# A fused gate and spectral mixer on eight cores: one table load, one residual add, one projection and two evictions moved

## The chip, the cores and the metric

The kernel runs on the 8 cores of one Trainium2 chip. Each core computes one image of the batch of eight, with the same program and the same constants, and no core speaks to another. The metric is the device time of the slowest core in microseconds (us), as the median of repeated runs. Each core has five engines with a queue of instructions of their own: TensorE (PE; its weight loads are listed apart as PEld), VectorE (DVE), ScalarE (ACT), GpSimd (POOL) and SyncE (SP), which issues most DMA transfers. Engines wait for each other only through semaphores that the code names. SBUF is the working memory, and PSUM the eight banks (bank0 to bank7) that TensorE writes its products to.

## The reference

Two layers follow each other on an input of 8 images of 64 by 64 pixels and 16 channels.

```
# layer 0: an oriented pool and a gate
h      = relu(conv3x3(x, w3, b3))
theta  = pi * sigmoid(conv1x1(h, w1, b1))
tan    = oriented_pool(x,  cos(theta), sin(theta))    # 9 bilinear samples along the direction
nor    = oriented_pool(x, -sin(theta), cos(theta))    # 9 across it
r      = relu(conv1x1(concat(tan, nor), wr, br))
w      = sigmoid(conv1x1(r, we, be))
x2     = (w[..., :16] + w[..., 16:]) * x
...
# layer 1: a spectral block and a convolutional block, both with a residual
h  = layernorm(x2) @ w_te + b_te
F  = fft2(h)                                          # over the image
fc = gelu(concat(real(F), imag(F)) @ w_fc + b_fc)
x1 = x2 + real(ifft2(fc)) @ w_tp + b_tp
h2 = layernorm(x1) @ w_fe + b_fe
d  = gelu(depthwise3x3(h2, w_dw) + b_dw)
y  = x1 + d @ w_fp + b_fp
```

## The kernel before

The order of work is written out by hand, engine by engine, in one block of code for each queue; there is no scheduler. A semaphore such as `kept_sb` counts finished pieces, and `wait_ge` holds an engine's queue until the count is there. The stages touched by the change, in order of time:

**The turned tiles (from about 13 us).** The oriented pool needs 19 shifted copies of a projected image. TensorE makes each in two steps, `from_tangent(s)` and `from_normal(s - 1)`, into a bank of the list `TURNED_BANKS = [7, 4, 0, 5, 6, 7, 0, ...]`; tile s runs its tangent half beside the normal half of tile s - 1, and tile s is complete when its normal half is. A bank can be written again when the tile before in it has been read. ScalarE reads the first 12 of them out to SBUF: `keep(s)` (L589 to L592, an eviction of 128x512). Tile 5 takes the bank of tile 0 and so waits for one eviction; tile 6 takes bank0, that of tile 2, and waits for three. Between the evictions ScalarE also makes the "distances" `far(n)` (L585 to L587), of which VectorE makes weights ("hats", L738); `far(3)` and `far(4)` write to a bank from which VectorE must first have read the first hat (`hats_made`).

**The gate and the first normalisation (from about 45 us).** VectorE multiplies the gate with the image in two halves of 32 columns each: L831 adds the two gates from SBUF, L833 multiplies the sum (`sq`, SBUF) with the image (`img`, SBUF) and gives `x2`. GpSimd adds a bias to it (L545 to L548) and so makes `x2b`, from SBUF to SBUF, also in two halves; TensorE adds `x2b` to the output banks with an identity (`residual`, L1070), as far as the queue allows beside the normalisation. VectorE sums `x2` (L836), TensorE turns the sums into means, and VectorE subtracts them (L847).

**The spectral block (from about 53 us).** Each of its products goes to PSUM and is read out by ScalarE and VectorE side by side. After the last Gelu (L659) TensorE makes `Z` in bank5 and bank6. Its evictions (`Z_out`, L399 to L402) are eight: VectorE reads the lower 64 partitions of each bank in two pieces, ScalarE the upper 64 in two. Then TensorE makes `P` from all of `Z`, in two parts, and P's first part is read by both engines (P_out, L391) before TensorE can use it. ScalarE's functions need a table for each family; a dummy activation on one column (`touch`) has it loaded ahead of its use: L649 for Gelu, L660 for the reciprocal root of the second normalisation.

**The last stage (from about 73 us).** Five pieces of the image (`PIECES`) pass through `convolved(i)` on TensorE, a Gelu on ScalarE (L683), `project(i)` on TensorE (L1206), which waits for that Gelu, and `y_out(i)`, the eviction with a bias: pieces 0, 1, 2 and 4 on VectorE in this order, piece 3 on ScalarE. Pieces 0 to 2 have 256 columns, pieces 3 and 4 have 128. SP stores the result in three transfers (L445, L447, L450): the first when pieces 0 and 1 are out, the second when piece 2 is, and the third when pieces 3 and 4 are. The projections of pieces 0 and 2 use the lower half of TensorE's columns, those of 1 and 3 the upper half.

Of the kernel before, what the change touches and what calls it, by code (L numbers as in the profile page):

```python
# [8 lines left out]
ALU = mybir.AluOpType  # L9
ACT = mybir.ActivationFunctionType  # L10
# [3 lines left out]
H, W, C = 64, 64, 16  # L14
HID, KR, GATE = 32, 8, 32
P = 128
CH = C // 2
# [31 lines left out]
KEPT = 12  # L49
# [215 lines left out]
def oriented_mixer(nc, win_in, img_in, zeros_in, edges_in, front_in, place_in, turn_in, late_in, masks_in, spec_in, out,  # L265
                   front_at, place_at, turn_at, late_at, masks_at, spec_at):
    with ExitStack() as ctx:
        def sb(name, *shape):
            return ctx.enter_context(nc.sbuf_tensor(name, list(shape), F32))
# [3 lines left out]
        def S(name):  # L273
            if name not in sems:
                sems[name] = ctx.enter_context(nc.semaphore(name))
            return sems[name]
# [5 lines left out]
        def K(name):  # L282
            for at, tile in ((front_at, front_sb), (place_at, place_sb), (turn_at, turn_sb), (late_at, late_sb), (masks_at, masks_sb), (spec_at, spec_sb)):
                if name in at:
                    r, c, n = at[name]
                    return tile[0:r, c:c + n]
            raise KeyError(name)
# [31 lines left out]
        x2 = sb("x2", P, W, CH)  # L319
# [13 lines left out]
        x2b = spare[:, 0:512].rearrange("p (c x) -> p c x", c=CH)  # L333
# [10 lines left out]
        touch, clock_zeros, eps = sb("touch", P, 1), sb("clock_zeros", P, P), sb("eps", P, 1)  # L344
# [48 lines left out]
        def results(eng, copy, e, name, out):  # L393

            for b in range(2):
                eng.wait_ge(S(f"{name}_ps"), b + 1)
                out(copy, b, e).then_inc(S(f"{name}_sb{e}"), 1)

        def Z_out(copy, q, kxh, ri):  # L399

            dst = Z[64 * ri:64 * ri + 64, :, kxh, 16 * q:16 * q + 16].rearrange("p c (n i) -> p n c i", i=2)
            return copy(dst, Z_ps[q][64 * kxh:64 * kxh + 64, :].rearrange("p (n r c i) -> p n r c i", n=8, r=2, i=2)[:, :, ri])  # L402
# [51 lines left out]
        def _(pl):  # L454
# [87 lines left out]
            pl.tensor_tensor(mixw[:, :, :], mix[:, :].unsqueeze(1).to_broadcast([P, 4, 2 * HID]),  # L542
                             K("kx_mask").unsqueeze(2).to_broadcast([P, 4, 2 * HID]), ALU.mult).then_inc(S("mixw_made"), 1)

            for h in range(2):  # L545
                half = slice(32 * h, 32 * h + 32)
                pl.wait_ge(S("x2_made"), h + 1)
                pl.tensor_tensor(x2b[:, :, half].rearrange("p c x -> p x c"), x2[:, half, :], K("b_tp").unsqueeze(1).to_broadcast([P, W // 2, CH]), ALU.add).then_inc(S("x2b_made"), 1)  # L548

        @block.scalar  # L550
        def _(act):
# [33 lines left out]
            def far(n):  # L585

                act.activation(far_ps[n], tab[:, :, n - 1:, :], ACT.Abs, bias=minus(n)).then_inc(S("far_made"), 1)  # L587

            def keep(s):  # L589

                act.wait_ge(S("turned_ps"), s + 1)
                copy(kept[:, s, :], turned_ps[s][:, :]).then_inc(S("kept_sb"), 1)  # L592
# [3 lines left out]
            def side_far(j0, j1):  # L596

                for j in range(j0, j1):
                    ins = act.activation(side_h[:, T + j, :], along, ACT.Abs, bias=minus(j))
                ins.then_inc(S("side_far"), 1)  # L600

            far(1)
            far(2)
            keep(0)
            act.wait_ge(S("hats_made"), 1)
            far(3)
            far(4)
            for s in range(1, KEPT):
                keep(s)
                if s == SIDE_FROM:  # L610
                    act.wait_ge(S("side_t_made"), 1)
                if s >= SIDE_FROM:
                    side_far(s - SIDE_FROM - T, s - SIDE_FROM - T + 1)
# [42 lines left out]
            for q in range(2):  # L656
                for n, h in enumerate((1, 0)):
                    act.wait_ge(S("G_ps"), 2 * q + n + 1)
                    act.activation(G[:, q, h, :], G_ps[q][h][:, :], ACT.Gelu, bias=K("b_fc")).then_inc(S("G_sb"), 1)  # L659
            act.activation(touch[:, :], clock_zeros[:, 0:1], ACT.Abs_reciprocal_sqrt, bias=1.0)  # L660
            for q in range(2):
                act.wait_ge(S("Z_ps"), q + 1)
                for ri in range(2):
                    Z_out(copy, q, 1, ri).then_inc(S("Z_sb1"), 1)
            results(act, copy, 0, "P", P_out)
            piece = [slice(16 * p, 16 * p + 16) for p in range(2)]
            for p in range(2):
# [241 lines left out]
        def _(pe):  # L909
# [172 lines left out]
            mm(ln_ps[0], K("half_mean"), st[:, 0, :]).then_inc(S("ln0_ps"), 1)  # L1082
            keep_clock(KEEP_NORM[1], bank[5])
            pe.wait_ge(S("dcrow_sb"), 1)
            pe.wait_ge(S("x2b_made"), 2)
            residual(0, range(0, 4))
            pe.wait_ge(S("ln0_square_sum"), 2)
            mm(root_ps, K("half_mean"), st[:, 2, :]).then_inc(S("root_ps"), 1)
# [110 lines left out]
            def convolved(i):  # L1199

                at, col, pair, n, _, _, _ = PIECES[i]
                for a in range(2):
                    ins = mm(bank[at][:, col:col + PER_PAIR * n], cw[:, a, :, :].rearrange("k o c -> k (o c)"), zT[:, pair:pair + n, :, a:a + SQUARES].rearrange("k s r j -> k (s r) j"), False, a == 1)
                ins.then_inc(S("d_ps"), 1)

            def project(i):  # L1206

                _, _, pair, n, at, row, col = PIECES[i]
                pe.wait_ge(S("dd_sb"), i + 1)
                mm(bank[at][row:row + 64, col:col + PER_PAIR * n], K("fp"), dd[:, PER_PAIR * pair:PER_PAIR * (pair + n)], False, True).then_inc(S("f_ps"), 1)  # L1210
# [15 lines left out]
            convolved(2)  # L1226
            project(0)
            project(1)
            pe.wait_ge(S("zT_late"), 2)
            convolved(3)  # L1230
            convolved(4)
            project(2)
            project(3)
            pe.wait_ge(S("y_sb0"), 2)
            project(4)
# [20 lines left out]
```

## Time and profile before

| | |
|---|---|
| median of 3 runs | 87.51 us (87.25 to 87.53) |
| the profiled execution | 87.25 us, of which 85.5 us are the span of its slowest core (core 4) |
| spans of the eight cores | 84.4 to 85.5 us |
| busy share of the span | PE 90%, PEld 61%, DVE 54%, ACT 45%, POOL 33% |
| chain that ended last | PE 69%, DVE 9%, ACT 9%, DMA 5%, issue 3% |

The span runs from the first to the last instruction of a core; the 1.75 us between span and time lie around it. The chain that ended last is the list of instructions followed back from the end, at each step to what released the instruction. An engine's busy share says little here, since the stages have different limits: TensorE is also kept busy with products of zeros that nobody reads (`keep_clock`), and its matmuls are pipelined, so that their records overlap.

### The profile page before, as it was taken

Reading aid. Unit: us, or ns where it says so; the run is one execution under the profiler, and the core shown is the slowest. Engines: PE = TensorE matmul, PEld = TensorE weight load, DVE = VectorE, ACT = ScalarE, POOL = GpSimd, SP = SyncE. Lnnn points to the kernel's source line nnn. Section 1 sums busy time; section 2 is a strip of 40 time slices with the busy share of each in tenths; the row PEclk is TensorE's granted clock in tenths of the full one; section 3 lists DMA queues with packets and bytes.
Section 4 is the critical chain, followed back from the end, with each engine's and each line's share of the span. In section 5 each row is a group of like instructions: output and inputs, shape, how many; then the busy total and the mean of one; then the engine's idle time right before and its main releaser. Section 6 shows DMA issues by size and latency. Waiting matters only on the chain.

```text
span 85.5 us, 2269 instructions; the slowest of 8 cores (84.4 to 85.5 us)
## 1 busy us (share of the span) xinstructions
PE 77.0 (90%) x950; PEld 51.9 (61%) x950; DVE 46.3 (54%) x120; ACT 38.8 (45%) x84; POOL 27.9 (33%) x52
## 2 busy tenths in 40 slices
PE   5998999999999999999999689997993999899940
PEld 5964975535563523334576578995392969677610
DVE  0000597799999999992014877564052157603440
ACT  4202138496799404001046638254799146831320
POOL 7100069978996499906500700000000000000000
PEclk9999999999999999999999999999999999999998
DMA  0997840250000000000000000000000000000012
GB/s 10 244 132 235 279 178 6 32 87 0 0 12 0 0 0 0 8 0 0 0 0 0 0 4 12 0 0 0 8 0 0 8 0 0 8 0 0 0 61 61
DMA packets 2437, 2.96 MB, mean 35 GB/s; under 512 B 1181, under 2 KB 1693, under 8 KB 2427
## 3 DMA queue, kind: packets, MB, share of 16 engines
q1 hardware_dynamic: 2283, 2.73, 13.0%
q8 instruction: 7, 0.11, 0.6%
q10 hardware_dynamic: 144, 0.09, 0.5%
q14 instruction: 3, 0.02, 0.1%
HBM read 2.54 MB, written 0.28 MB: 33 GB/s over the span
## 4 chain that ended last, share of the span: by engine, by line
PE 69%; DVE 9%; ACT 9%; DMA 5%; issue 3%; DVEq 1%; SPq 0%; ACTq 0%
PE bank L910 68%; DMA win<-in_win 5%; ACT prod L552 3%; DVE x L833 2%; ACT L660 2%; ACT prod L659 1%; DVE kept L831 1%; DVE st L890 1%; DVE st L852 1%; DVE st L836 1%; PE bank L1117 1%; ACT prod L636 1%; ACT hid L560 1%; DVE prod L411 1%; DVE kept L886 1%
## 5 line engine op out<-in xcount | busy, mean ns | idle before, releaser
L910 PE MATMUL bank<-near_diff,turn_c 64*64 64x512 f32 x60 | 16.6, 595 | 0.0
L910 PE MATMUL bank<-near_sum,turn_c 64*64 64x512 f32 x60 | 16.6, 594 | 0.0
L910 PE MATMUL bank<-clock_zeros 128*128 128x128 f32 x74 | 13.0, 328 | 1.0 <-DVE clock_zeros L696 1.0
L910 PEld LDWEIGHTS bank<-clock_zeros 128*128 128x128 f32 x74 | 11.0, 229 | 2.6 <-issue 1.2
L910 PEld LDWEIGHTS bank<-near_sum,turn_c 64*64 64x64 f32 x60 | 6.4, 132 | 6.5 <-issue 4.8
L910 PE MATMUL bank<-prod,place_c 128*64 128x512 f32 x40 | 9.2, 600 | 0.0
L552 ACT ACTIVATE prod<-bank 128x256 f32<-128x256 f32 (+1 forms) x14 | 5.7, 414 | 6.4 <-PE bank L910 4.3
L810 DVE TENSOR_TENSOR prod<-kept,bank 128x512 f32<-128x512 f32 x12 | 7.8, 677 | 0.0
L910 PE MATMUL bank<-near_sum,place_c 64*64 64x512 f32 x16 | 7.4, 602 | 0.1
L552 ACT ACTIVATE kept<-bank 128x512 f32<-128x512 f32 x12 | 6.8, 594 | 1.4 <-PE bank L910 1.4
L910 PE MATMUL bank<-projp,turn_c 64*64 64x512 f32 x16 | 7.3, 605 | 0.0
L910 PE MATMUL bank<-spec_c,prod 128*64 128x64 f32 (+1 forms) x192 | 5.5, 222 | 1.4 <-ACT prod L552 1.4
L910 PEld LDWEIGHTS bank<-near_diff,turn_c 64*64 64x64 f32 x60 | 6.5, 132 | 0.0
L910 PEld LDWEIGHTS bank<-spec_c,prod 128*64 128x64 f32 (+1 forms) x192 | 5.2, 128 | 1.7 <-issue 1.6
L910 PEld LDWEIGHTS bank<-prod,place_c 128*64 128x64 f32 x40 | 2.6, 136 | 4.9 <-issue 4.0
L910 PE MATMUL bank<-zT,cw 128*128 128x256 f32 (+1 forms) x20 | 4.5, 357 | 0.1
L910 PE MATMUL bank<-spec_c,kept 128*64 128x32 f32 (+1 forms) x96 | 4.6, 241 | 0.0
L476 POOL TENSOR_TENSOR near_sum<-projp 128x512 f32<-128x512 f32 x1 | 1.3, 1260 | 8.9 <-ACT projp L552 8.9
L910 PEld LDWEIGHTS bank<-spec_c,kept 128*64 128x64 f32 x96 | 4.0, 137 | 0.3
L810 DVE TENSOR_TENSOR prod<-bank,weights 128x512 f32<-128x512 f32 x6 | 4.1, 681 | 0.0
L473 POOL TENSOR_TENSOR near_diff<-projp 128x512 f32<-128x512 f32 x3 | 3.8, 1275 | 0.0
L472 POOL TENSOR_TENSOR near_sum<-projp 128x512 f32<-128x512 f32 x3 | 3.8, 1270 | 0.0
(178 smaller groups left out, 133.9 us busy)
## 6 DMA issues: line engine op xcount, KB each, us to landing
late_w<-in_late SPq DMA_DIRECT2D x1, 656.0 KB, 8.1
spec_c<-in_spec SPq DMA_DIRECT2D x1, 482.0 KB, 7.2
win<-in_win SPq DMA_DIRECT2D x2, 198.0 KB, 4.0
turn_c<-in_turn SPq DMA_DIRECT2D x1, 256.0 KB, 6.4
img<-in_img SPq DMA_DIRECT2D x1, 256.0 KB, 6.5
border<-border_scratch SPq DMA_DIRECT2D x2, 72.0 KB, 3.1
out<-prod SPq DMA_DIRECT2D x1, 128.0 KB, 1.8
out<-prod SPq DMA_DIRECT2D x2, 64.0 KB, 2.0
```

Of the source, the lines that this page charges most:

```text
L411: return op(dst, src, bias=K("b_fp")[rows, :], **how) if how else op(dst, src, K("b_fp")[rows, :], None, ALU.add)
L472: pl.tensor_tensor(near_sum[:, n - 1, :], shifted(n), shifted(-n), ALU.add).then_inc(S("far_added"), 1)
L473: pl.tensor_tensor(near_diff[:, n - 1, :], shifted(n), shifted(-n), ALU.subtract).then_inc(S("far_added"), 1)
L476: pl.tensor_tensor(near_sum[:, 0, :], shifted(1), shifted(-1), ALU.add).then_inc(S("next_added"), 1)
L552: copy = lambda dst, src, **kw: act.activation(dst, src, ACT.Copy, **kw)
L560: act.activation(hid[:, :, :].rearrange("p j y -> p (j y)"), conv_ps, ACT.Relu, bias=K("b3")).then_inc(S("hid_sb"), 1)
L636: act.activation(tg[:, 32 * h:32 * h + 32, :, :].rearrange("p x s c -> p (x s c)"), gate_ps[h][:, :], ACT.Tanh, scale=0.5).then_inc(S("tg_ ...
L659: act.activation(G[:, q, h, :], G_ps[q][h][:, :], ACT.Gelu, bias=K("b_fc")).then_inc(S("G_sb"), 1)
L660: act.activation(touch[:, :], clock_zeros[:, 0:1], ACT.Abs_reciprocal_sqrt, bias=1.0)
L810: v.tensor_tensor(pixels(prod[:, 1 + s, :]), pixels(turned), by_channel(weight), ALU.mult).then_inc(S("prod_made"), 1)
L833: v.scalar_tensor_tensor(out=x2[:, half, :], in0=sq[:, half, :], scalar=0.5, in1=img[:, half, :], op0=ALU.mult, op1=ALU.mult).then_inc(S(" ...
L910: mm = lambda o, l, rhs, start=True, stop=True: pe.matmul(o, l, rhs, start=start, stop=stop, skip_group_check=True)
```

## The change

Four edits, on three queues and in what they wait for.

1. The table load at L660, with its dummy activation, moves behind ScalarE's four evictions of Z.
2. GpSimd makes `x2b` in one instruction of 128x512 instead of two of 128x256, and starts it when the second half of `x2` is there; TensorE waits for one piece instead of two.
3. ScalarE evicts tiles 0, 1 and 2 ahead of the third and fourth distance, where it evicted tile 0 alone.
4. TensorE projects piece 2 ahead of the convolutions of pieces 3 and 4, where it did so behind them.

```diff
-            for h in range(2):
-                half = slice(32 * h, 32 * h + 32)
-                pl.wait_ge(S("x2_made"), h + 1)
-                pl.tensor_tensor(x2b[:, :, half].rearrange("p c x -> p x c"), x2[:, half, :], K("b_tp").unsqueeze(1).to_broadcast([P, W // 2, CH]), ALU.add).then_inc(S("x2b_made"), 1)
+            pl.wait_ge(S("x2_made"), 2)
+            pl.tensor_tensor(x2b[:, :, :].rearrange("p c x -> p x c"), x2[:, :, :], K("b_tp").unsqueeze(1).to_broadcast([P, W, CH]), ALU.add).then_inc(S("x2b_made"), 1)
...
             far(1)
             far(2)
-            keep(0)
+            for s in range(3):
+                keep(s)
             act.wait_ge(S("hats_made"), 1)
             far(3)
             far(4)
-            for s in range(1, KEPT):
+            for s in range(3, KEPT):
                 keep(s)
...
-            act.activation(touch[:, :], clock_zeros[:, 0:1], ACT.Abs_reciprocal_sqrt, bias=1.0)
             for q in range(2):
                 act.wait_ge(S("Z_ps"), q + 1)
                 for ri in range(2):
                     Z_out(copy, q, 1, ri).then_inc(S("Z_sb1"), 1)
+            act.activation(touch[:, :], clock_zeros[:, 0:1], ACT.Abs_reciprocal_sqrt, bias=1.0)
             results(act, copy, 0, "P", P_out)
...
-            pe.wait_ge(S("x2b_made"), 2)
+            pe.wait_ge(S("x2b_made"), 1)
             residual(0, range(0, 4))
...
             project(0)
             project(1)
+            project(2)
             pe.wait_ge(S("zT_late"), 2)
             convolved(3)
             convolved(4)
-            project(2)
             project(3)
             pe.wait_ge(S("y_sb0"), 2)
             project(4)
```

What stands in the queues at three places, before and after. The line numbers of the changed kernel are lower by one or two.

ScalarE among the turned tiles, before: `kept` rows are evictions (of bank7 tile 0, of bank4 tile 1, of bank0 tile 2, of bank5 tile 3), rows from `tab` are distances.

```order
L587 ACTIVATE bank3<-tab,place_c 128x512
L587 ACTIVATE bank1<-tab,place_c 128x384
L552 ACTIVATE kept<-bank7 128x512
L587 ACTIVATE bank3<-tab,place_c 128x256
L587 ACTIVATE bank3<-tab,place_c 128x128
L552 ACTIVATE kept<-bank4 128x512
L552 ACTIVATE kept<-bank0 128x512
L552 ACTIVATE kept<-bank5 128x512
```

The same place after the change.

```order
L585 ACTIVATE bank3<-tab,place_c 128x512
L585 ACTIVATE bank1<-tab,place_c 128x384
L550 ACTIVATE kept<-bank7 128x512
L550 ACTIVATE kept<-bank4 128x512
L550 ACTIVATE kept<-bank0 128x512
L585 ACTIVATE bank3<-tab,place_c 128x256
L585 ACTIVATE bank3<-tab,place_c 128x128
L550 ACTIVATE kept<-bank5 128x512
```

The evictions of bank4 and bank0 have moved ahead of the two shorter distances.

ScalarE around Z, before: the first two rows are the last Gelus, bank5 and bank6 hold Z, bank0 and bank7 the ScalarE halves of P.

```order
L659 ACTIVATE prod<-bank1,late_w 128x512
L659 ACTIVATE prod<-bank0,late_w 128x512
L660 ACT_TABLE_LOAD
L660 ACTIVATE touch<-clock_zeros 128x1
L552 ACTIVATE prod<-bank5 64x8x16x2 x2
L552 ACTIVATE prod<-bank6 64x8x16x2 x2
L552 ACTIVATE prod<-bank0 128x256
```

The same place after the change.

```order
L658 ACTIVATE prod<-bank1,late_w 128x512
L658 ACTIVATE prod<-bank0,late_w 128x512
L550 ACTIVATE prod<-bank5 64x8x16x2 x2
L550 ACTIVATE prod<-bank6 64x8x16x2 x2
L663 ACT_TABLE_LOAD
L663 ACTIVATE touch<-clock_zeros 128x1
L550 ACTIVATE prod<-bank0 128x256
```

The load and its dummy now stand between the copies of Z and the first copy of P, and no other load has come in.

TensorE at the end, before: rows from `zT,cw` are convolutions (pieces 2, 3, 4 in bank5, bank6, bank7), rows from `prod,late_w` are projections (pieces 0 and 1, then 2, 3 and 4).

```order
L910 MATMUL bank5<-zT,cw 128x256 x2
L910 MATMUL bank0<-prod,late_w 64x256 x2
L910 MATMUL bank6<-zT,cw 128x128 x2
L910 MATMUL bank7<-zT,cw 128x128 x2
L910 MATMUL bank4<-prod,late_w 64x256
L910 MATMUL bank4<-prod,late_w 64x128
L910 MATMUL bank0<-prod,late_w 64x128
```

The same place after the change.

```order
L909 MATMUL bank5<-zT,cw 128x256 x2
L909 MATMUL bank0<-prod,late_w 64x256 x2
L909 MATMUL bank4<-prod,late_w 64x256
L909 MATMUL bank6<-zT,cw 128x128 x2
L909 MATMUL bank7<-zT,cw 128x128 x2
L909 MATMUL bank4<-prod,late_w 64x128
L909 MATMUL bank0<-prod,late_w 64x128
```

The projection of piece 2 (bank4, 64x256) has moved ahead of the last two convolutions and no longer stands beside that of piece 3.

## Rows read from the trace of the kernel before

**Rows 1.** Chain that ended last: start us, us, engine, tile, line, xcount.

```profile
19.12 26.21 PE bank L910 x200
...
46.51 0.42 DVE x L833
...
47.30 0.86 DVE x L833
...
63.01 1.28 ACT L660
...
66.26 2.10 PE bank L910 x64
```

**Rows 2.** Timeline around Z: start us, us, engine, line, operands, xcount [idle before <-releaser].

```profile
61.62 2.11 PE L910 MATMUL bank<-late_w,prod 128*64 128x64 f32 x64
62.82 1.82 DVE L402 COPY prod<-bank 64x256 f32<-64x256 f32 x4 [3.36 <-PE bank L910]
64.52 1.60 ACT L552 ACTIVATE prod<-bank 64x256 f32<-64x256 f32 x4
67.45 0.38 ACT L552 ACTIVATE prod<-bank 128x256 f32<-128x256 f32 x1 [1.33 <-PE bank L910]
```

**Rows 3.** Timeline of POOL, DVE and PE around x2.

```profile
47.01 0.88 POOL L548 TENSOR_TENSOR kept<-x,late_w 128x256 f32<-128x256 f32 x1 [5.01 <-DVE x L833]
48.25 0.76 POOL L548 TENSOR_TENSOR kept<-x,late_w 128x256 f32<-128x256 f32 x1 [0.36 <-DVE x L833]
...
48.09 0.73 DVE L836 TENSOR_REDUCE st<-x 128x32 f32<-128x256 f32 x2
49.35 0.76 DVE L847 SCALAR_TENSOR_TENSOR kept<-bank,x 128x256 f32<-128x256 f32 x2 [0.53 <-PE bank L910]
...
50.19 0.66 PE L910 MATMUL bank<-spec_c,kept 128*64 128x32 f32 x16
```

**Rows 4.** Timeline of PE, ACT and DVE among the turned tiles.

```profile
16.75 0.59 PE L910 MATMUL bank<-near_diff,turn_c 64*64 64x512 f32 x1
...
17.75 0.59 PE L910 MATMUL bank<-near_sum,turn_c 64*64 64x512 f32 x1
...
18.18 0.59 PE L910 MATMUL bank<-near_sum,turn_c 64*64 64x512 f32 x1
...
19.12 0.61 PE L910 MATMUL bank<-near_sum,place_c 64*64 64x512 f32 x1
...
17.20 0.77 ACT L587 ACTIVATE bank<-tab,place_c 128x256 f32<-128x256 f32 x2 [1.29 <-DVE hats L738]
...
18.39 0.58 ACT L552 ACTIVATE kept<-bank 128x512 f32<-128x512 f32 x1
...
18.66 0.41 DVE L738 TENSOR_SCALAR hats<-bank 128x256 f32<-128x256 f32 x1
```

**Rows 5.** Timeline of the last stage: ACT, PE, DVE, then SP's issues.

```profile
79.66 0.38 ACT L683 ACTIVATE prod<-bank 128x256 f32<-128x256 f32 x1 [1.50 <-PE bank L910]
...
79.82 0.39 PE L910 MATMUL bank<-prod,late_w 128*64 128x256 f32 x2
80.14 0.38 PE L910 MATMUL bank<-zT,cw 128*128 128x128 f32 x1
...
81.33 0.28 ACT L683 ACTIVATE prod<-bank 128x128 f32<-128x128 f32 x1 [0.17 <-PE bank L910]
...
81.75 0.40 PE L910 MATMUL bank<-prod,late_w 128*64 128x128 f32 x2
...
81.91 0.87 DVE L411 TENSOR_SCALAR prod<-bank,late_w 64x256 f32<-64x256 f32 x2 [0.67 <-PE bank L910]
...
81.95 0.36 ACT L411 ACTIVATE prod<-bank,late_w 64x128 f32<-64x128 f32 x1 [0.34 <-PE bank L910]
...
82.41 0.53 SPq L447 DMA_DIRECT2D out<-prod  x1
...
83.04 0.54 SPq L450 DMA_DIRECT2D out<-prod  x1
```

## The prediction

> **What bounds the kernel now.** I read three views in this order. First the chain of waits, which says where a saving can reach the end at all. From 19.12 us it stays on TensorE for 26.21 us [rows 1]: among the turned tiles only what delays TensorE counts, and VectorE, GpSimd and ScalarE only where they hold it up. After that the chain goes from engine to engine. Two of its pieces are odd. VectorE's multiplication by the image (L833) takes 0.42 us for the first half and 0.86 us for the second, of the same shape, and a ScalarE row at L660, which is no arithmetic but the table load, stands on it with 1.28 us. Then the timeline around each edit, which says who stood still, and for whom. Last the end of the timeline, because a chain that ends in three stores can hide which of them came last.
>
> **Table load behind the copies of Z.** Now the load begins when the last Gelu is out (63.01) and ScalarE's four copies of Z begin behind it at 64.52 and end at 66.12; TensorE starts P at 66.26, 0.14 later [rows 1, 2]. VectorE, with no load in its way, began its four at 62.82 and ended at 64.64. So ScalarE alone is late, by almost 1.5 us. Without the load its first two copies start at about 63.02 and end at 63.82 (1.60 us for four). The other two need the second half of Z, which TensorE ends at 61.62 + 2.11 = 63.73, so they run to about 64.63. Both engines are then through at 64.64, and P starts at 64.64 + 0.14 = 64.78: a gain of 1.48 us.
>
> The load does not vanish. It now runs from 64.64 to 65.92, its dummy to about 66.15 (now 63.01 to 64.52 holds both). ScalarE is next wanted for P's first part, which comes 67.45 - 66.26 = 1.19 us after P starts, at 65.97. So its copy ends at about 66.53 instead of 66.35. TensorE is busy with the second part of P until about 64.78 + 1.9 = 66.7 (a little under the 2.10 of the chain's row, whose last record is still draining), so these 0.18 us fall under its work: cost 0, with a margin near nothing. Were the cover gone, they would be the price. Bounds of this edit: 1.30 to 1.50 us.
>
> Here a rule of the Trainium skill speaks against the edit. The rows show a load of 1.28 us and the first copy 1.51 us after the load began, dummy included [rows 1, 2]. The page "ScalarE: Activation LUTs", section "What ACT_TABLE_LOAD costs", states about 1283 ns for the load, as here, and some 1380 ns of drain on top for each switch. By the row the sum is as above; by the rule the load would not fit under P, which is the second rival below.
>
> **The residual add in one piece.** GpSimd's first half (47.01 to 47.89) begins just ahead of VectorE's second L833 (47.30 to 48.17), which takes 0.86 us instead of 0.42 and ends soon after GpSimd does; GpSimd reads `x2` from SBUF, and L833 reads both its inputs there [rows 1, 3]. I read the extra 0.44 us as VectorE held up until GpSimd is done. In the changed kernel GpSimd starts behind the second half of `x2`, so L833 takes 0.42 and everything behind it on the chain comes 0.44 us sooner. What runs beside GpSimd then? The two sums (L836), which stood beside its second half and took 0.73 for both, and the subtraction (L847), whose first input is in PSUM; nothing in the rows shows either held up. The new instruction's length is not in the trace: at least the 0.76 of one half, at most both, 1.64 us. It starts 0.08 us after `x2` (as 48.25 after 48.17), at 47.80, and so ends at 49.44 at the latest. TensorE comes to the residual at 50.19 - 0.44 = 49.75: 0.3 us to spare, cost 0. Without that cover the price would be what the add is late. Gain 0.44, bounds 0 (all of it held up again at L847) and 0.44.
>
> **Three evictions ahead of two distances.** TensorE's tiles follow each other in passes of 0.43 us (17.75, 18.18), so tile 6 was due at 18.61, and came at 19.12 [rows 4]. It waits for the third eviction, which ran from 18.39 to 18.97. But tile 2 was complete at 16.75 + 0.59 = 17.34; ScalarE spent 1.29 us idle, waiting for VectorE's first hat, and then 0.77 on two distances with the evictions queued behind them. In the new order the third eviction runs at about 17.4 to 18.0, and tile 6 starts when due: gain 19.12 - 18.61 = 0.51 us on the engine that is the chain. The next eviction now comes behind the distances, at about 18.6 to 19.2, ahead of tile 7, due 0.86 us after tile 6 at 19.47: 0.1 us to spare once the eviction's signal is 0.14 us old. The distances end at about 18.7 instead of 17.97; VectorE takes up the third at 18.66 in any case, so it loses under 0.1 us, off the chain. Bounds: 0.3 (tile 7 waits in its place) and 0.51.
>
> **The third projection.** Here I expect a loss. Piece 2's Gelu ends at 80.04, and with the 0.14 us from Gelu to projection (81.61 to 81.75, piece 4) its projection cannot start before 80.18. TensorE now goes on with convolution 3 at 80.14 without a gap [rows 5]. The projection has two passes of 256 columns, the second 0.22 to 0.27 us behind the first, and 0.31 us from the second to the next convolution (79.82 to 80.14). So convolution 3 starts at 80.71 to 80.76, some 0.6 us late, and pieces 3 and 4 follow with their Gelus: the last projection starts at 82.35 instead of 81.75 and ends at 82.75. Now piece 2 was projected beside piece 3 while the last Gelu ran, so what is saved there was hidden. What comes back is at the stores: now VectorE has piece 2 ahead of piece 4 and ends both at 82.78, and the third store waits for SP to be done with the second (82.41 + 0.53 = 82.94) and goes out at 83.04. After the change VectorE takes piece 4 at once (82.79 to 83.15, by the 0.36 of the same shape on ScalarE), SP is free, and the store goes out about 0.1 later, at 83.24. Loss 0.20 us. Bounds: a gain of 0.2, if the store now follows its data at once and convolution 3 is late by only 0.2, and a loss of 0.6, if nothing comes back.
>
> **Sum.** 1.48 + 0.44 + 0.51 - 0.20 = 2.23 us less than the profiled execution's 87.25: 85.02. That execution lies 0.26 us below the median of the runs shown, 87.51, from which the sum gives 85.28. I take a value between the two, 85.1 us. The four places lie one behind the other, and each later stage waits for the one before, so the gains add.
>
> **Rivals.** (1) *The copies of Z hinder each other.* With the load gone both engines read the same bank at the same time, in halves of the partitions; if they took turns, eight copies of 0.45 us from 62.82 would end at about 66.4 and the gain would be gone: 86.6 us. Against it: at the end VectorE (81.91) and ScalarE (81.95) read two halves of one bank together, and ScalarE still ends at 82.31 [rows 5]. Chance 0.04. (2) *The load holds up P.* If the engine stood as long again after the load as during it, the load and dummy would end 1.3 us later, P's first copy at 67.8, and 1.2 us of the gain would go: 86.3 us. That is the page's drain put to work. Against it: the first copy now comes 0.23 us after the load's end, dummy included. Chance 0.03. (3) *Another wait takes tile 6's place*, tile 7 or a later one: up to 0.5 us back, 85.6. For it speaks the 0.1 us margin; chance 0.08. (4) *The one-piece add holds up L847* as it did L833: up to 0.44 back, 85.5; against it the PSUM input; chance 0.06. (5) *The end comes out even or better*: 84.7 to 84.9; chance 0.04. (6) *Slower:* the distances now stand behind tiles 1 and 2. If the eviction of tile 2 had to wait for its tile, the fourth distance, and with it all of VectorE's weights, would come later one for one. VectorE is ahead of TensorE there by an amount that the chain does not show, so the kernel gets slower only once the fourth distance ends more than 2.2 us plus that lead later than 18.7, at 20.9 or beyond. Against it: tile 2 is complete at 17.34 and waits for nothing that ScalarE does behind it. Time then above 87.5; chance 0.02.
>
> **How the numbers follow.** The forecast, all three gains whole and a small loss at the end, has the rest, 0.73, and 84.7 to 85.4 for its own range. With rivals 3, 4 and 5 the range of 84.6 to 85.8 us holds about 0.88; rivals 1, 2 and 6 stay out. A change of 0.3% (0.26 us) is about what a measurement of this kernel can tell from none. All cases but the last are beyond it on the fast side; leaving something for two rivals at once, 0.95 faster, 0.03 the same, 0.02 slower.
>
> **What would show it.** In the profile after: P starts 0.14 us after VectorE's last copy of Z, and the load stands right behind ScalarE's; both L833 take 0.42 us, and L847 still 0.76 for two; tile 6 starts 0.43 us after the second pass of tile 5; and convolution 3 starts some 0.9 us after the last pass of projections 0 and 1 where it was 0.31, with the third store waiting for piece 4 instead of SP. The prediction is wrong if Z's copies grow beyond 0.42 us, if P's second use of TensorE waits for ScalarE, or if tile 7 stands where tile 6 stood.

## The result, and the profile after

| | before | after |
|---|---|---|
| time, first comparison | 87.38 us (87.23 to 87.53, 4 runs) | 85.11 us (84.86 to 86.85, 4 runs) |
| time, compared again later | 87.35 us (86.73 to 87.46, 11 runs) | 85.27 us (85.19 to 85.38, 5 runs) |
| profiled execution: time, span of its slowest core | 87.25, 85.5 us (core 4) | 84.86, 83.0 us (core 1) |
| busy share: PE, DVE, ACT, POOL | 90, 54, 45, 33% | 92, 55, 47, 33% |

The ratio is 0.973 (95% interval 0.969 to 0.977) in the first comparison and 0.978 (0.975 to 0.980) in the second: the change makes the kernel about 2.2 us faster. Runs in which some cores show a lower granted clock are left out of every ratio and of the medians of the experiments below; here it is the one at 86.85 us (core 4 at a clock of 0.98, 1.6 to 2.5 us longer than the other cores), without which the median of the first comparison is 84.92 us.

Where the time came from is told by stages. For each of the eight cores I took the time between two marks in the trace; the table has the median over the cores.

| stage, from mark to mark | before | after | difference | forecast |
|---|---|---|---|---|
| first turned tile to the product that folds them | 18.92 | 18.37 | -0.55 | -0.51 |
| first to end of second multiplication by the image | 1.66 | 1.22 | -0.44 | -0.44 |
| end of the last Gelu ahead of Z to start of P | 3.27 | 1.81 | -1.46 | -1.48 |
| convolution 2 to the issue of the third store | 4.55 | 4.62 | +0.08 | +0.20 |
| third store to the last instruction | 2.42 | 2.70 | +0.29 | 0 |
| sum | | | -2.08 | -2.23 |

The stages between these differ by 0.003 us at most. Only what lies ahead of the first tile varies: 12.69 us before and 12.49 after, and 12.37 to 12.86 in the profiles of all the kernels below, none of which touches that part. From the second comparison's 87.35 the sum of -2.08 gives 85.27, which is what was measured; that it fits to the hundredth is chance, as the runs of one kernel that count lie up to 0.2 to 0.7 us apart.

The chain of waits of the kernel after, in the columns of [rows 1]. The lines of the code stand one or two lower now.

```profile
7.95 36.48 PE bank L909 x335
...
45.60 0.42 DVE x L832
...
46.40 0.43 DVE x L832
...
57.90 7.64 PE bank L909 x166
```

TensorE carries the chain from 7.95 us through all of the turned tiles without a break, where it began anew with tile 6 at 19.12 [rows 1]; both multiplications by the image last 0.42 and 0.43; the table load has left the chain, and TensorE stays on it from the product ahead of Gelu through Z and P.

The timeline of the kernel after around Z, which answers to [rows 2]: start us, us, engine, line, operands, xcount [idle before <-releaser].

```profile
61.45 1.83 DVE L402 COPY prod<-bank 64x256 f32<-64x256 f32 x4 [3.33 <-PE bank L909]
61.65 1.64 ACT L550 ACTIVATE prod<-bank 64x256 f32<-64x256 f32 x4
...
63.31 1.28 ACT L663 ACT_TABLE_LOAD   x1
63.41 1.98 PEld L909 LDWEIGHTS bank<-spec_c,prod 128*64 128x64 f32 x64 [0.15 <-DVE prod L402]
...
64.61 0.20 ACT L663 ACTIVATE touch<-clock_zeros 128x1 f32<-128x1 f32 x1
...
64.82 0.39 ACT L550 ACTIVATE prod<-bank 128x256 f32<-128x256 f32 x1
...
65.32 0.64 PE L909 MATMUL bank<-prod,spec_c 128*64 128x128 f32 x8
65.56 0.39 ACT L550 ACTIVATE prod<-bank 128x256 f32<-128x256 f32 x1 [0.35 <-PE bank L909]
```

The two engines now end their copies of Z together, at 63.28 and 63.29, and P's first weight load follows at 63.41. The load stands right behind, and ScalarE's first copy of P 0.01 us behind the dummy. TensorE takes up P's first part at 65.32, 0.11 us behind the end of that copy, so little is to spare there; ahead of the second copy ScalarE has 0.35 us of idle time.

The timelines of the kernel after around `x2`, of GpSimd, VectorE and TensorE, to be held against [rows 3].

```profile
46.91 1.33 POOL L546 TENSOR_TENSOR kept<-x,late_w 128x512 f32<-128x512 f32 x1 [5.62 <-DVE x L832]
...
46.74 0.74 DVE L835 TENSOR_REDUCE st<-x 128x32 f32<-128x256 f32 x2
48.01 0.75 DVE L846 SCALAR_TENSOR_TENSOR kept<-bank,x 128x256 f32<-128x256 f32 x2 [0.53 <-PE bank L909]
...
48.85 0.66 PE L909 MATMUL bank<-spec_c,kept 128*64 128x32 f32 x16
```

The add in one piece takes 1.33 us and ends at 48.24; the subtraction, which begins beside its end, is as long as before (0.75 for two), and TensorE comes to the residual 0.6 us after the add is done.

The timelines of PE, ACT and DVE among the turned tiles after, for [rows 4].

```profile
17.39 0.59 PE L909 MATMUL bank<-near_sum,turn_c 64*64 64x512 f32 x1
...
17.82 0.59 PE L909 MATMUL bank<-near_sum,turn_c 64*64 64x512 f32 x1
...
18.25 0.59 PE L909 MATMUL bank<-near_sum,place_c 64*64 64x512 f32 x1
...
17.03 0.60 ACT L550 ACTIVATE kept<-bank 128x512 f32<-128x512 f32 x1 [0.39 <-PE bank L909]
17.53 0.77 ACT L585 ACTIVATE bank<-tab,place_c 128x256 f32<-128x256 f32 x2
18.22 1.13 ACT L550 ACTIVATE kept<-bank 128x512 f32<-128x512 f32 x2
...
16.12 1.16 DVE L737 TENSOR_SCALAR hats<-bank 128x512 f32<-128x512 f32 x2
...
18.32 0.62 DVE L737 TENSOR_SCALAR hats<-bank 128x256 f32<-128x256 f32 x2
```

Tile 6 starts at 18.25, 0.43 us after the second pass of tile 5, and TensorE has no idle time of 0.06 us or more from 12 to 34 us. VectorE takes the third hat up 2.20 us behind the first one (16.12 to 18.32); before it was 2.18 (from 16.48, in the trace of before, to 18.66 [rows 4]).

The timeline of the last stage after, PE, ACT, DVE and SP's issues mixed, for [rows 5].

```profile
76.84 0.38 ACT L682 ACTIVATE prod<-bank 128x256 f32<-128x256 f32 x1 [1.50 <-PE bank L909]
...
77.85 1.16 PE L909 MATMUL bank<-zT,cw 128*128 128x128 f32 x8
...
78.95 0.53 SPq L447 DMA_DIRECT2D out<-prod  x1
...
79.41 0.36 ACT L411 ACTIVATE prod<-bank,late_w 64x128 f32<-64x128 f32 x1
...
79.91 0.36 DVE L411 TENSOR_SCALAR prod<-bank,late_w 64x128 f32<-64x128 f32 x1 [0.99 <-PE bank L909]
80.30 0.50 SPq L450 DMA_DIRECT2D out<-prod  x1
```

Without the third projection, convolution 3 would have followed the last pass of projections 0 and 1, which the trace has at 77.01, by 0.31 as before, at 77.32; it comes at 77.85, 0.54 late. VectorE has piece 4 to itself and ends it at 80.27, and the store goes out 0.03 later, at 80.30; SP was done with the second store at 79.48.

That leaves the 0.29 us behind the third store, which no edit names. Two rows show it, GpSimd's part of the closing barrier, in which every engine waits for the others at the end: operation, count, duration in ns, first and last start us. First the kernel before, then the kernel after.

```profile
L267 POOLq EVENT_SEMAPHORE  x2: 17/17/17, 85.3 to 85.4; - x2
```

```profile
L267 POOLq EVENT_SEMAPHORE  x2: 17/17/17, 82.5 to 82.9; - x2
```

The two semaphore instructions stood 0.08 us apart on each of the eight cores, and stand 0.41 apart now. The list of DMA queues on the page of the profile shows another difference that goes with it. Again before, then after: packets, megabytes, share of 16 engines.

```profile
q14 instruction: 3, 0.02, 0.1%
```

```profile
q14 instruction: 2, 0.02, 0.1%
```

Queue 14 brings GpSimd's instructions, in blocks of 8192 bytes. Before, three blocks were loaded within the span, at about 25, 50 and 52 us. After, two are, at about 25 and 51; the third stands in the DMA records of every core behind the end of the span, by 0.6 to 0.9 us. It begins 0.7 to 1.0 us behind the second of the two semaphore instructions, so that instruction cannot have waited for its data; what fills the longer gap, the rows do not show. The one edit that touches GpSimd's program is the residual add, which is one instruction now instead of two (65 rows of GpSimd in the trace instead of 66).

### The profile page after: what moved, and what is told of

Read it like the earlier page. It is cut to its first block, busy times and chain, and to the rows that moved or that the text cites. A ratio compares the mean times of both kernels' runs of the same rounds, so it can differ in the third digit from the quotient of the medians.

```text
span 83.0 us, 2268 instructions; the slowest of 8 cores (82.4 to 83.0 us)
## 1 busy us (share of the span) xinstructions
PE 76.7 (92%) x950; PEld 51.8 (62%) x950; DVE 45.7 (55%) x120; ACT 39.0 (47%) x84; POOL 27.6 (33%) x51
## 4 chain that ended last, share of the span: by engine, by line
PE 81%; DVE 9%; ACT 4%; issue 2%; DVEq 0%; ACTq 0%
PE bank L909 80%; ACT prod L550 1%; DVE x L832 1%; DVE kept L830 1%; DVE st L889 1%; DVE st L851 1%; DVE st L835 1%; PE bank L1116 1%; ACT prod L635 1%; ACT hid L558 1%; DVE prod L388 1%; DVE kept L885 1%; DVE st L881 1%; DVE prod L391 1%; DVE kept L846 1%
## 5 line engine op out<-in xcount | busy, mean ns | idle before, releaser
L909 PE MATMUL bank<-near_sum,turn_c 64*64 64x512 f32 x60 | 16.1, 593 | 0.0
L909 PE MATMUL bank<-near_diff,turn_c 64*64 64x512 f32 x60 | 16.1, 593 | 0.0
L550 ACT ACTIVATE prod<-bank 128x256 f32<-128x256 f32 (+1 forms) x14 | 5.8, 417 | 4.9 <-PE bank L909 2.8
L682 ACT ACTIVATE prod<-bank 128x256 f32<-128x256 f32 (+1 forms) x5 | 1.7, 341 | 5.2 <-PE bank L909 5.2
L476 POOL TENSOR_TENSOR near_sum<-projp 128x512 f32<-128x512 f32 x1 | 1.3, 1259 | 8.5 <-ACT projp L550 8.5
```

The source lines that it names most:

```text
L476: pl.tensor_tensor(near_sum[:, 0, :], shifted(1), shifted(-1), ALU.add).then_inc(S("next_added"), 1)
L550: copy = lambda dst, src, **kw: act.activation(dst, src, ACT.Copy, **kw)
L682: act.activation(dd[:, PER_PAIR * pair:PER_PAIR * (pair + n)], bank[at][:, col:col + PER_PAIR * n], ACT.Gelu).then_inc(S("dd_sb"), 1)
L909: mm = lambda o, l, rhs, start=True, stop=True: pe.matmul(o, l, rhs, start=start, stop=stop, skip_group_check=True)
```

## The experiments

My theory after the result: the three gains stand apart from each other and have the causes that the prediction gave them; the moved projection costs 0.08 us; and the add in one piece costs 0.29 at the end, because GpSimd loads its last block of instructions only in the closing barrier. That the load itself fills the time does not fit the DMA records above; what the runs below test is whether the number of GpSimd's instructions makes the end longer. The main rival: the longer end comes from the stores, whose spacing has changed (81.26, 82.41 and 83.04 before; 78.44, 78.95 and 80.30 now). The first four kernels share their runs of the kernel before (87.35 us, 11 runs).

**The change again.** No edit; the second comparison in the table above.

> The changed kernel itself, for comparison on one chip. Ratio to before about 0.973. Medians over the eight cores: 4.62 us from the first record of convolution 2 to the issue of the third store (before 4.55), and 2.70 us from that issue to the end of the span (before 2.42).

Measured 85.27 us, ratio 0.9776 (0.9748 to 0.9804). All stages are as in the first profile.

**The change without the moved projection.**

```diff
             project(0)
             project(1)
-            project(2)
...
             convolved(4)
+            project(2)
             project(3)
```

> The change without its fourth edit: projection 2 stands behind the convolutions again. My theory: the edit costs 0.08 us up to the third store and nothing behind it, because the 0.29 us lost behind the third store belong to GpSimd, whose last instruction block is loaded only in the closing barrier since it issues one instruction fewer. So 4.55 us from convolution 2 to the third store, still 2.70 us from there to the end, and a time 0.1 us under the change. Rival: the 0.29 us come with the stores, because the third store now goes out alone, long behind the second; then the last stretch falls back to 2.42 us and the time is 0.36 us under the change.

Measured 85.36 us, ratio 0.9779 (0.9748 to 0.9809). Convolution 2 to the third store is 4.55 us again, 0.08 less; but the end still takes 2.74, and the barrier's two instructions still stand 0.41 apart. So the stores are not the cause of the longer end. Of 0.08 us nothing can be seen in the time, which came out 0.09 above that of the change where 0.1 less was expected, with runs 0.4 us apart.

**The residual add in two instructions again, both behind the second half of `x2`.**

```diff
             pl.wait_ge(S("x2_made"), 2)
-            pl.tensor_tensor(x2b[:, :, :] ...)
+            for h in range(2):
+                half = slice(32 * h, 32 * h + 32)
+                pl.tensor_tensor(x2b[:, :, half] ...)
...
-            pe.wait_ge(S("x2b_made"), 1)
+            pe.wait_ge(S("x2b_made"), 2)
```

> The change with the residual add in two instructions again, both behind the second half of x2, so that GpSimd issues as many instructions as before and still leaves VectorE alone. My theory: GpSimd's last block is loaded at about 51 us again, its two last barrier instructions stand 0.08 us apart instead of 0.41, and the stretch from the third store to the end falls from 2.70 to about 2.42 us; both multiplications by the image take 0.42 us; time 0.3 us under the change. Rival (the stores): the stretch stays at 2.70 us and the time is that of the change.

Measured 85.01 us (84.74 to 85.32, 6 runs), ratio 0.9743 (0.9711 to 0.9775). The timelines of GpSimd and of VectorE at the subtraction, and the row of the barrier in this kernel:

```profile
47.47 1.48 POOL L548 TENSOR_TENSOR kept<-x,late_w 128x256 f32<-128x256 f32 x2 [5.61 <-DVE x L834]
...
48.58 0.75 DVE L848 SCALAR_TENSOR_TENSOR kept<-bank,x 128x256 f32<-128x256 f32 x2 [0.53 <-PE bank L911]
```

```profile
L267 POOLq EVENT_SEMAPHORE  x2: 17/17/17, 83.1 to 83.1; - x2
```

The two halves take 1.48 us where one piece took 1.33, still covered, and the subtraction, which runs beside them for 0.37 us, keeps its 0.75; the stage of the multiplications keeps its 1.22; and the end is 2.39 again, with a gap of 0.09 in the barrier and the third block loaded at about 51 us. So it is the later start of the add that gains, and the one instruction fewer that costs.

**Both of these.** The diffs of the last two together.

> The change without its fourth edit and with the add in two instructions, both behind the second half of x2. My theory: 4.55 us from convolution 2 to the third store and 2.42 us from there to the end, 0.36 us under the change, ratio to before about 0.969. Rival (the stores): the same time, but already reached by the kernel with the projection alone put back.

Measured 84.98 us (84.79 to 85.06, 5 runs), ratio 0.9741 (0.9712 to 0.9769): the three gains, with 4.55 and 2.42 us at the end as in the kernel before. It has the lowest median of the kernels timed several times, though by 0.03 us only from that of the add in two instructions, which cannot be told apart. By the stages it is 0.36 us ahead of the change, and 0.29 by the medians; the intervals of the two ratios overlap.

The next seven share theirs too (87.34 us, 19 runs): four that have one edit alone on the kernel before, and three variants of the changed kernel with a single time each.

**The table load alone.** The diff is the third hunk of the change.

> The kernel before with the moved table load alone. By my theory the four edits act in four places that do not touch each other, so this one gives all of its stage and nothing else: from the end of the last Gelu ahead of Z to the start of P 3.27 becomes 1.81 us, the second part of P starts without waiting for ScalarE, and every other stage keeps its length; the last two instructions of GpSimd's closing barrier stay 0.08 us apart. Time about 87.35 - 1.46 = 85.9 us. The rival, that the gains hang together (an earlier start of P meets a transfer or an engine that is late for another reason), would show a later stage that is longer here, and less than 1.3 us gained.

Measured 85.94 us (4 runs), ratio 0.9836 (0.9813 to 0.9860), which is 1.43 us less. From Gelu to P 1.81 us, every other stage as before, the end 2.42.

**The residual add alone.** The first hunk, with the wait that belongs to it.

> The kernel before with the residual add in one piece alone. My theory: the stage of the multiplication by the image shortens from 1.66 to 1.22 us (0.44), but GpSimd issues one instruction fewer, so its last block of instructions is loaded in the closing barrier, and from the third store's issue to the end it takes 2.70 instead of 2.42 us. Net about 0.15 us faster, 87.2 us, hardly to be told from no change. The rival, that the longer end belongs to the stores of the moved projection, would leave the end at 2.42 here and give 86.9 us.

Measured 87.27 us (10 runs), ratio 0.9990 (0.9975 to 1.0006), no change that can be told. The multiplications take 1.22, a gain of 0.44; the end takes 2.74, a loss of 0.33, with the barrier's gap at 0.41 and the third block loaded at the end. Taken alone this edit gives almost all of its gain back at a place some 37 us later.

**The evictions alone.** The second hunk.

> The kernel before with the three evictions ahead of the two distances alone. My theory: from the first turned tile to the fold 18.92 becomes 18.37 us, the rest keeps its length, and the end stays at 2.42 us. Time about 87.35 - 0.55 = 86.8 us. The rival, that VectorE's later weights cost something further on that the other edits covered, would show a longer stage behind the tiles and a smaller gain.

Measured 86.64 us (3 runs), ratio 0.9919 (0.9894 to 0.9944), which is 0.71 us less with 0.49 to 0.93 in the interval. The turned tiles take 18.37, and nothing behind them is longer.

**The projection alone.** The last hunk.

> The kernel before with the third projection moved alone. My theory: from convolution 2 to the third store 4.55 becomes 4.62 us (0.08 later), and the end behind the store stays at 2.42 us, since GpSimd's code is that of before. Time the same within what can be told, 87.4 us. The forecast on record said 0.20 later; the rival for the longer end, that the stores now close together are completed later, gives an end of 2.70 us and a time of 87.7 us.

Measured 87.39 us (9 runs), ratio 1.0000 (0.9984 to 1.0016). Convolution 2 to the third store 4.62 us, the end 2.39: the 0.08 is there, and no longer end. The end is even a little shorter with this edit, by 0.02 to 0.04 in each of three pairs of kernels that differ in it alone (2.39 for 2.42 twice, 2.70 for 2.74). So by the stages the edit costs 0.04 to 0.05 us in all, and the add in one piece 0.31 to 0.33 at the end, between pairs that differ in the add alone.

The four ratios taken alone make -1.43, -0.09, -0.71 and 0.00, together -2.23 us; the four edits at once -1.96 to -2.36 in the two comparisons. They add, as far as this can tell.

**GpSimd reads something else.** An instruction without any use, ahead of the add in one piece.

```diff
+            pl.wait_ge(S("x2_made"), 1)
+            pl.tensor_tensor(near_diff[:, 0, 0:256], near_sum[:, 0, 0:256], near_sum[:, 1, 0:256], ALU.add)
             pl.wait_ge(S("x2_made"), 2)
```

> The changed kernel, with one more instruction on GpSimd that has nothing to do with the image: a sum of two unrelated 128x256 arrays from SBUF to SBUF, begun when the first half of x2 is there, as the first half of the residual add was before. Theory: VectorE's multiplication of two SBUF inputs is held as long as GpSimd reads SBUF, whatever it reads. Then the second multiplication takes about 0.86 us again instead of 0.42. And as GpSimd has one instruction more, the two last instructions of its closing barrier stand 0.08 us apart again, with the end 2.42 us behind the third store. The rival, that it was the common data of the add and the multiplication (x2 read while its other half is written), leaves the multiplication at 0.42.

**GpSimd only writes.** The same place, another instruction.

```diff
+            pl.wait_ge(S("x2_made"), 1)
+            pl.memset(near_diff[:, 0, :], 0.0)
             pl.wait_ge(S("x2_made"), 2)
```

> The changed kernel, with one more instruction on GpSimd in the same place that only writes: it fills an unrelated 128x512 array with zeros. Theory: what holds VectorE is GpSimd's reading, so the second multiplication stays at 0.42 us. The rival, that any work of GpSimd on SBUF holds it, gives about the length of the filling, up to 0.86 us. The closing barrier is short again (0.08 us), as GpSimd has one instruction more.

The timelines of GpSimd and VectorE at the second multiplication (L834 in both), first with the reading instruction, then with the writing one.

```profile
46.71 0.84 POOL L546 TENSOR_TENSOR near_diff<-near_sum 128x256 f32<-128x256 f32 x1 [4.82 <-DVE x L834]
...
47.00 0.83 DVE L834 SCALAR_TENSOR_TENSOR x<-kept,img 128x256 f32<-128x256 f32 x1
```

```profile
46.55 0.53 POOL L546 MEMSET near_diff<- 128x512 f32 x1 [4.80 <-DVE x L834]
...
46.86 0.42 DVE L834 SCALAR_TENSOR_TENSOR x<-kept,img 128x256 f32<-128x256 f32 x1
```

The times are 85.48 and 84.92 us. With the reading instruction the multiplication takes 0.83 us although the two engines have no data in common; with the writing one, which covers half of it too, it takes 0.42. So it is GpSimd's reading that delays VectorE, whatever is read, and no semaphore in the code makes VectorE wait there. If the multiplication's own work is 0.42, it began at 47.41, 0.14 ahead of the end of GpSimd's record; before it was the same, 48.17 - 0.42 = 47.75 against 47.89 [rows 3]. That fits an engine that stands still until GpSimd is nearly done and then runs at its own pace; these rows do not rule out that it runs slowly beside GpSimd instead. By the Trainium skill, page "SBUF — State Buffer", section "Who interferes with whom", a VectorE instruction with two inputs in SBUF contends with a GpSimd instruction that reads SBUF, not with one that only writes it. The trace agrees, with 0.83 and 0.42 us. In both kernels GpSimd has its 66 rows again, and the end is 2.39 us, with 0.09 in the barrier: of these two, it does not matter which instruction is added.

**Six evictions ahead of the distances.** This measures the lead of VectorE, on which the sixth rival turned.

```diff
-            for s in range(3):
+            for s in range(6):
                 keep(s)
...
-            for s in range(3, KEPT):
+            for s in range(6, KEPT):
```

> The changed kernel with six evictions instead of three ahead of the third and fourth distance, to see how far VectorE is ahead of TensorE (the sixth rival of the forecast, whose lead the chain did not show). The sixth eviction cannot start before tile 5 is complete, so the fourth distance comes some 2 us later than the 18.3 of the changed kernel, and the third and later weights of VectorE with it. Theory: VectorE's lead takes most of that up, and the stage of the turned tiles, 18.37 us, gets longer by less than half of the delay (up to 1 us). The rival, no lead, makes it longer by about the whole 2 us.

86.84 us. VectorE and TensorE in this kernel:

```profile
16.40 1.16 DVE L737 TENSOR_SCALAR hats<-bank 128x512 f32<-128x512 f32 x2
...
21.17 0.62 DVE L737 TENSOR_SCALAR hats<-bank 128x256 f32<-128x256 f32 x2 [2.69 <-ACT bank L585]
```

```profile
29.70 0.61 PE L909 MATMUL bank<-near_sum,turn_c 64*64 64x512 f32 x1 [0.86 <-DVE prod L809]
```

The third hat comes 4.77 us behind the first one, where it was 2.20: 2.57 us later. TensorE pays only at the end of the stage, where it waits for VectorE's products, and the stage takes 20.06 us, 1.69 more. So VectorE's lead was 2.57 - 1.69, about 0.9 us; this is an estimate, which takes the delay of the third hat to reach the last product whole. My theory let less than half of the delay through and the rival all of it; it was two thirds, so neither is right.

**Two table loads** (87.0 us for the kernel before, one run beside it).

```diff
+            act.activation(touch2[:, :], clock_zeros[:, 0:1], ACT.Exp)
             act.activation(touch[:, :], clock_zeros[:, 0:1], ACT.Abs_reciprocal_sqrt, bias=1.0)
             results(act, copy, 0, "P", P_out)
```

> The changed kernel with a second, useless table load of ScalarE (a dummy activation of the exponential, on one column) behind the copies of Z and ahead of the moved one, to measure the cover of the load, which the forecast gave a margin near nothing. In the changed kernel ScalarE's first copy of P ends at 65.21 us and the engine then stands idle for 0.35 us, until TensorE has the next part of P ready. Theory: a load costs its row, 1.28 us, and its dummy with the gaps about 0.22, and nothing behind it; so the second one makes ScalarE 1.51 us later, of which 0.35 are covered, and the stage from P to the second normalisation's rows of z gets 1.15 us longer (7.03 to 8.2), every other stage staying as it is: about 86.4 us. The rival, that the engine needs as long again after each load before it goes on, gives a first copy about 1.3 us behind each dummy, and 2.5 us or more in that stage.

86.5 us. ScalarE, and then TensorE where it waits for it:

```profile
63.92 1.28 ACT L663 ACT_TABLE_LOAD   x1
65.22 0.20 ACT L663 ACTIVATE touch<-clock_zeros 128x1 f32<-128x1 f32 x1
65.43 1.28 ACT L664 ACT_TABLE_LOAD   x1
66.72 0.20 ACT L664 ACTIVATE touch<-clock_zeros 128x1 f32<-128x1 f32 x1
66.94 0.66 ACT L550 ACTIVATE prod<-bank 128x256 f32<-128x256 f32 x2
```

```profile
67.37 1.09 PE L910 MATMUL bank<-prod,spec_c 128*64 128x128 f32 x16 [1.24 <-ACT prod L550]
```

A load with its dummy makes 1.51 us (63.92 to 65.43), the second one the same (to 66.94), and what comes next starts 0.01 behind each. The stage from P to the second normalisation grew by 1.07 us, from 7.03 to 8.11 (1.15 expected): 0.43 of the second load was covered (1.505 - 1.073). Only 0.07 of it is covered where TensorE takes up P's first part: in the medians over the cores it does so 3.32 us behind P's start instead of 1.89, which is 1.44 later. The rest of the cover lies behind that, above all in the wait of TensorE for P's second part, which falls away here: the 16 matmuls of both parts run without a break. The Trainium skill's page "ScalarE: Activation LUTs", section "What ACT_TABLE_LOAD costs", puts some 1380 ns of drain on top of the load for every switch to a different set. The load of 1.28 us is there in this trace, such a drain is not.

## Why the prediction came out as it did

**The time** of 85.1 us lies between the two medians, 84.92 and 85.27, and the mechanism of each gain held. The sum of the stages was -2.08 us and not -2.23. Nearly all of the difference is the end of the kernel: one term there was too large by 0.12, and one was missing that is worth 0.29. That these two errors partly cancel, and that 85.1 was chosen between two starting points 0.26 us apart, is why the time came out closer than the sum: this is luck.

**Table load behind the copies of Z: right** (1.46 for 1.48). P's first weight load starts 0.13 after VectorE's last copy and the copies did not hinder each other: 1.83 and 1.64 us for four, 1.82 and 1.60 before [rows 2]. This rules the first rival out. The second rival, a load that holds the engine up as long again, is out by the 0.01 us behind it, in one load and in two. My margin "near nothing" was right for the place that I named: TensorE takes up P's first part 1.88 us after P's start (63.44 to 65.32), for which I had 1.9, and two loads put what is covered there at 0.07 us. But what is late there does not cost its whole length, as I had said: TensorE waits again for P's second part, which ScalarE takes up 2.12 us after P's start (63.44 to 65.56), and two loads put the whole cover at 0.43.

**The residual add: right in its gain** (0.44), in its length (1.33, within 0.76 to 1.64) and in the subtraction that it does not hold up (fourth rival). The cause, VectorE held up by GpSimd's reads, was an inference from two rows; the reading and the writing instruction have shown it. **Wrong in its price.** I set the cost of making one instruction out of two at nothing beyond its length under TensorE's cover. With one instruction fewer GpSimd takes 0.33 us longer between the two instructions of the closing barrier, and the end of the kernel is 0.31 to 0.33 longer, in the change and alone; with one instruction more of any kind tried it is not. That goes with a later load of GpSimd's last instruction block, but how the two hang together stays open. This part of the step had no term and no rival.

**Three evictions ahead of two distances: right** (0.55 for 0.51; tile 6 comes 0.51 sooner, and from it to the fold it takes 12.82 us instead of 12.86). On the clock of the kernel before, which was 0.36 us behind at tile 5, tile 6 starts at 18.61, as due, and the distances end at 18.65 (forecast 18.7). VectorE lost 0.02 us. Tile 7 did not wait (third rival). The sixth rival needed VectorE's lead; that is about 0.9 us by the estimate above, so the distances would have had to come that much later before the first loss.

**The third projection: right in sign, mis-sized** (+0.08 for +0.20). Convolution 3 came 0.54 us late and not 0.6. Against this VectorE got 0.22 back, as foreseen: piece 4 is out 2.42 us after convolution 3 starts, instead of 2.64. And the store followed its data after 0.03 us, where I had allowed 0.1; before it was 0.27, since SP was busy [rows 5]. 0.54 - 0.22 - 0.24 is the 0.08. The term for the end of the kernel was only as good as its last mark: I followed it to the issue of the store, and took what comes behind it as given.

## What to carry to other kernels

A change of the number of instructions can itself be a change: here one instruction fewer on GpSimd cost 0.33 us in the closing barrier, on the path of every core. Look there when the end grows and no edit names it; the list of DMA queues, with one instruction block fewer in the span, was the sign of it. Where an instruction of VectorE with two inputs in SBUF takes twice its usual time, look at what GpSimd reads beside it and start that later; the length of GpSimd's own work matters little if somebody else covers it. And follow the sum to the last instruction of the span, not only to the last store.

## What the runs showed of the hardware

**Instruction blocks.** In all 14 profiles, on all eight cores of each, the same two things go together: with 66 rows of GpSimd its third block of 8192 bytes is loaded at 50 to 53 us, and the barrier's two instructions stand 0.08 to 0.09 us apart; with 65 rows it is loaded at the end, and they stand 0.40 to 0.43 apart. The two kernels with the add in two instructions and the two with a useless instruction beside the add in one piece are in the first group, and no edit on another engine moved a kernel from one group to the other. In the second group the load begins 0.7 to 1.0 us behind the second of these instructions, so its data are not what that one waits for. What makes an engine ask for its next block, and what GpSimd does in the 0.33 us, was not measured. The Trainium skill, page "Runtime: NRT & Kernel Launch", section "Instruction fetch mechanics", tells of blocks of 16 KiB and calls the cost of crossing from one to the next mostly hidden. Queue 8 agrees, with blocks of 16384 bytes; GpSimd's, on queue 14, are of 8192. In the second group the end is longer by 0.31 to 0.33 us, so if a crossing is the cause, this one is not hidden.

**How sharply stages repeat.** A stage ahead of the stores that no edit touches has the same length within 0.01 us in the medians over the cores, from profile to profile, while the times of one kernel lie up to 0.2 to 0.7 us apart and the front varies by 0.5. An edit worth 0.08 us can be read from the marks, and not from the time.
